# First norm of the first pair: x kept in SBUF and overwritten by w, its statistics moved into the row phase of the weight fold

**Profiler page.** One profiled execution on the slowest core, in us unless ns is written; L12 is line 12 of the kernel. 1 busy time (PEld: TensorE's weight loads), 2 busy tenths in 40 slices (PEclk: granted clock), 3 DMA queues, 4 the chain that ended last, 5 costly groups with the idle time before them and its releaser, 6 DMA issues.

```text
span 2864.0 us, 42980 instructions; the slowest of 8 cores (2833.2 to 2864.0 us)
## 1 busy us (share of the span) xinstructions
PE 2622.3 (92%) x11747; PEld 1167.3 (41%) x11984; DVE 1877.4 (66%) x2654; ACT 908.2 (32%) x1487; POOL 938.3 (33%) x783
## 2 busy tenths in 40 slices
PE   5869989899999987988988999999999999899999
PEld 2324434344444432433433444444444444344444
DVE  0458697756778569645783568785667856853553
ACT  2235313125211132522541442312521114332441
POOL 3004363413211234345563323341321123433334
PEclk9979999999999998999998999999999999999999
DMA  9958989653344575488659545465343355349118
GB/s 159 199 201 194 214 205 226 205 170 110 125 129 129 197 174 152 130 233 208 162 131 272 166 133 151 155 183 177 107 128 129 123 189 164 119 131 252 56 58 252
DMA packets 216311, 472.67 MB, mean 165 GB/s; under 512 B 19984, under 2 KB 56848, under 8 KB 215568
## 3 DMA queue, kind: packets, MB, share of 16 engines
q1 hardware_dynamic: 185248, 413.27, 45.5%
q0 software_dynamic: 30832, 56.63, 12.9%
HBM read 391.71 MB, written 134.74 MB: 184 GB/s over the span
## 4 chain that ended last, share of the span: by engine, by line
PE 61%; DVE 15%; DMA 10%; issue 7%; POOL 3%; ACT 2%; SPq 2%; DVEq 1%; POOLq 0%; ACTq 0%
PE pb L312 60%; DVE ring L666 3%; DVE e L666 2%; DVE s L666 2%; DMA y<-s 2%; DMA f_d<-dw_d 2%; DMA c_x<-s 1%; DMA s<-c_x 1%; DVE hfa L666 1%; DMA c_w<-e 1%; PE pb L350 1%; DVE xn2b L666 1%; DMA ring<-dw_fgu 1%; DVE s L903 1%; DMA ring<-dw_fd 1%
## 5 line engine op out<-in xcount | busy, mean ns | idle before, releaser
L312 PE MATMUL pb<-u,ring 128*128 128x512 bf16 x4390 | 997.9, 381 | 48.4 <-DVE ring L666 18.7
L312 PEld LDWEIGHTS pb<-u,ring 128*128 128x128 bf16 x4480 | 437.1, 98 | 587.9 <-issue 73.8
L666 DVE TENSOR_TENSOR s<-pb,s 128x512 f32<-128x512 f32 x608 | 412.0, 688 | 333.2 <-PE pb L312 291.2
L312 PE MATMUL pb<-xn,ring 128*128 128x512 bf16 x1756 | 389.7, 380 | 23.4 <-DVE xn L666 18.0
L312 PE MATMUL pb<-xn2a,ring 128*128 128x512 bf16 x1319 | 312.0, 393 | 51.5 <-DVE s L666 36.0
L666 DVE TENSOR_TENSOR ring<-ring 128x1024 bf16<-128x1024 bf16 (+1 forms) x360 | 340.2, 948 | 26.3 <-DVE e L666 2.9
L1430 POOL TENSOR_TENSOR s<-s 128x512 f32<-128x512 f32 x144 | 188.5, 1310 | 476.5 <-ACT s L1131 241.2
L1129 ACT ACTIVATE s<-pb 128x512 f32<-128x512 f32 x320 | 189.4, 596 | 449.2 <-PE pb L312 417.0
L312 PE MATMUL pb<-xn2b,ring 128*128 128x512 bf16 x1316 | 298.3, 382 | 16.0 <-DVE s L666 8.7
L1430 POOL TENSOR_TENSOR ch<-s 128x512 bf16<-128x512 f32 x96 | 142.1, 1487 | 505.5 <-DVE s L666 442.2
L312 PEld LDWEIGHTS pb<-xn,ring 128*128 128x128 bf16 x1792 | 175.1, 98 | 236.2 <-issue 27.8
(11 more groups left out here) (126 smaller groups left out, 2283.8 us busy)
## 6 DMA issues: line engine op xcount, KB each, us to landing
s<-c_x SPq DMA_DIRECT2D x146, 256.0 KB, 6.0
ring<-cw_bc SPq DMA_DIRECT2D x48, 768.0 KB, 4.2
c_x<-s SPq DMA_DIRECT2D x128, 256.0 KB, 5.3
ring<-cw_o SPq DMA_DIRECT2D x32, 768.0 KB, 5.6
ring<-cw_bc SPq DMA_DIRECT2D x48, 512.0 KB, 4.5
e<-x SPq DMA_DIRECT2D x86, 256.0 KB, 4.7
ring<-cw_a SPq DMA_DIRECT2D x24, 768.0 KB, 4.1
ring<-cw_fgu SPq DMA_DIRECT2D x24, 768.0 KB, 4.4
```

The source lines that it names most:

```text
L312: return t.matmul(out, lhsT, rhs, start=start, stop=stop, skip_group_check=True)
L666: return v.tensor_tensor(out, a, b, op)
```

**Starting point.**

| | us |
|---|---|
| median of 3 runs | 2933.08 |
| lowest and highest run | 2873.74, 3184.54 |
| the profiled execution's own time | 2865.59 |
| its span, core 2 (slowest of 8; fastest 2833.2) | 2864.0 |
| PE busy in the span | 2622.3 (92%) |
| DVE, ACT, POOL busy | 1877.4, 908.2, 938.3 |
| PE busy in 20 to 60 of the span | 26.87 of 40 |
| PE busy in 80 to 120 | 39.78 of 40 |
| PE busy in 120 to 160 | 20.71 of 40 |
| PE busy in 180 to 200 | 5.37 of 20 |

**Reference program.**

```python
def block(x):                                   # x: (8, 4096, 1024) f32, one sequence per core
    w  = layernorm(x)                           # eps 1e-5
    xn = w * rsqrt(mean(w * w) + 1e-6) * norm_w
    u  = (xn @ in_w.T + in_b) * sigmoid(xn @ gate_w.T + gate_b)
    b, c, d = u @ b_w.T + b_b, u @ c_w.T + c_b, u @ d_w.T + d_b
    hs = scan(h = a * h + b)                    # along the sequence, a = sigmoid(-a_log)
    x1 = x + w + (c * hs + d) @ out_w.T + out_b # w is the residual inside the layer
    z  = layernorm(x1)
    return x1 + (silu(z @ wg.T) * (z @ wu.T)) @ wd.T
```

**Patch.** x of the first pair is loaded once, 16 tiles, each into a place of its own: half 0 into the second weight ring buffer (`RG[:, 1]`) and `E[:, 3]`, half 1 into scratch tiles. `ln1_keep` takes the place of `ln1_tile` for n < 2 and writes w over x, with two tiles of E as temporaries. The row phase uses banks 0 to 6; the statistics of half 0 stand in it after rows 7 and 9, and the eighth group of the first slice becomes the first of 25 later groups (n = 0, into bank 1). The statistics of half 1 stand after groups n = 5 and n = 7. On VectorE the eight `ln1_keep(0, f)` come ahead of the evictions of the first slice. On the queue of GpSimd the raw weights of unit 0 and unit 1 come after the last slice of d_w, and those of unit 1 wait until w of half 0 is stored. The stores are in another order.

```diff
+    f_xu = at("f_xu", U_O + 50 * KB, [3, L], F32)
+    f_xc = at("f_xc", CH_O + 54 * KB, [L], F32)
+    RGF = RG.bitcast(F32)
...
-                for b in range(8):
+                for b in range(7):
                     it, mh = b // 2, b % 2
                     x = mm(pb[b][:], f_d[:, 0, k, 128 * it:128 * (it + 1)],
                            f_out[:, k, 512 * mh:512 * (mh + 1)], k == 0, k == 15)
                     if k == 15:
                         x.then_inc(p_fold, 1)
+                if k == 7:
+                    for f in range(8):
+                        ln1_sum(0, 0, f)
+                if k == 9:
+                    ln1_squares(0, 0)
 
             t.wait_ge(v_ob, 3)
             t.wait_ge(a_fe, 1)
@@ -529,30 +537,29 @@
                     x = mm(pb[0][:, 2 * f:2 * f + 2], f_out[:, k, 128 * f:128 * (f + 1)],
                            s_db[:, :, k], k == 0, k == 15)
             x.then_inc(p_ob, 1)
-            t.wait_ge(v_fe, 4)
-            for f in range(8):
-                ln1_sum(0, 0, f)
-            for g in range(24):
-                s, b = 1 + g // 8, g % 8
+            for n in range(25):
+                s, b = (n + 7) // 8, (n + 7) % 8
                 it, mh = b // 2, b % 2
                 if b == 0:
                     t.wait_ge(m_d[s % 2], 16 * ((s + 1) // 2))
-                if g == 0:
+                if n == 6:
                     t.wait_ge(v_ob, 5)
-                if g >= 7:
-                    t.wait_ge(a_fe, 4 + g - 6)
-                elif g % 2 == 0:
-                    t.wait_ge(a_fe, g // 2 + 1)
+                elif n == 7:
+                    t.wait_ge(v_fe, 4)
+                elif n > 7:
+                    t.wait_ge(a_fe, 4 + n - 7)
+                elif n % 2 == 0:
+                    t.wait_ge(v_fe, n // 2 + 1)
+                else:
+                    t.wait_ge(a_fe, (n + 1) // 2 + 1)
                 for k in range(16):
-                    x = mm(pb[g % 7][:], f_d[:, s % 2, k, 128 * it:128 * (it + 1)],
+                    x = mm(pb[(n + 1) % 7][:], f_d[:, s % 2, k, 128 * it:128 * (it + 1)],
                            f_out[:, k, 512 * mh:512 * (mh + 1)], k == 0, k == 15)
                 x.then_inc(p_fold, 1)
-                if g == 0:
-                    ln1_squares(0, 0)
-                if g == 15:
+                if n == 5:
                     for f in range(8):
                         ln1_sum(0, 1, f)
-                if g == 16:
+                if n == 7:
                     ln1_squares(0, 1)
             t.wait_ge(a_fe, 4 + 24)
...
             e.wait_ge(m_os, 64)
+            if tile >= 5:
+                for b in range(2):
+                    e.wait_ge(m_ws[b], 128)
...
-        return (E[:, 3], E[:, 4], S[:, 9])[j % 3], m_x[j % 3], 16 * (j // 3 + 1)
+        j = 16 * (n - 2) + 8 * second + f
+        return (E[:, 3], E[:, 4], S[:, 9])[j % 3], m_x[j % 3], (64, 64, 128)[j % 3] + 16 * (j // 3 + 1)
+
+    def x_keep(n, f):
+
+        if n == 0:
+            return RGF[:, 1, f] if f < 7 else E[:, 3]
+        if f < 4:
+            return S[:, (5, 8, 6, 9)[f]]
+        return f_xu[:, f - 4] if f < 7 else f_xc
...
+        def ln1_keep(n, f):
+            x, t = x_keep(n, f), E[:, 5 + f % 2]
+            c = 8 * n + f + 1
+            if f == 0:
+                v.wait_ge(a_ln1, 4 * (n + 1))
+                v.wait_ge(a_sq1, 8 * (n + 1))
+            tt(t, x, E[:, 2], ALU.subtract).then_inc(v_sub, 1)
+            v.wait_ge(v_sub, c)
+            v.scalar_tensor_tensor(XN[:, f % 4, (0, 1, 3, 5)[2 * n + f // 4]], t, nw[:, f:f + 1], E[:, 0],
+                                   ALU.mult, ALU.mult).then_inc(v_xs, 1)
+            v.wait_ge(v_xs, c)
+            tt(t, t, E[:, 1], ALU.mult).then_inc(v_tr, 1)
+            v.wait_ge(v_tr, c)
+            tt(x, t, x, ALU.add).then_inc(v_w, 1)
             if n == 1 and f >= 4:
-                v.wait_ge(v_xs, 8 * n + f + 1)
                 moving_w(XN, f - 4, v_xn)
...
+            ln1_mean(0)
+            ln1_var(0)
+            for f in range(8):
+                ln1_keep(0, f)
+            for b in (1, 3, 5):
                 evict(b)
...
+            evict(7)
+            sums_o(0)
             sums_od(0)
-            ln1_var(0)
-            sums_o(0)
-            for f in range(8):
-                ln1_tile(0, f)
+            ln1_mean(1)
+            ln1_var(1)
             sums_o(1)
             sums_od(1)
+            for f in range(8):
+                ln1_keep(1, f)
             sums_o(2)
             sums_od(2)
-            ln1_mean(1)
+            assemble(0)
             sums_o(3)
-            ln1_var(1)
-            for f in range(4):
-                ln1_tile(1, f)
-            assemble(0)
-            for f in range(4, 8):
-                ln1_tile(1, f)
             sums_od(3)
...
+            if n < 2:
+                x = x_keep(n, f)
+                if f == 0 and n == 1:
+                    s.wait_ge(m_x[2], 128)
+                elif f % 4 == 0 and n == 0:
+                    s.wait_ge(m_x[f // 4], 64)
+            else:
+                x, m, c = x_buf(n, 0, f)
+                s.wait_ge(m, c)
...
             for f in range(8):
                 ln1_first(0, f, 0)
+            s.wait_ge(v_ones, 2)
+            ln1_chain(0)
             for b in (0, 2, 4, 6):
                 evict(0, b)
-            s.wait_ge(v_ones, 2)
             copies(0)
-            ln1_chain(0)
+            for f in range(8):
+                ln1_first(1, f, 0)
             for b in range(8):
                 evict(1, b)
+            ln1_chain(1)
             copies(1)
-            for b in range(3):
+            for b in range(8):
                 evict(2, b)
-            for f in range(4):
-                ln1_first(1, f, 0)
-            evict(2, 3)
-            for f in range(4, 8):
-                ln1_first(1, f, 0)
-            evict(2, 4)
             copies(2)
-            for b in range(5, 8):
-                evict(2, b)
-            evict(3, 0)
+            for b in range(4):
+                evict(3, b)
             copies(3)
-            ln1_chain(1)
-            for b in range(1, 8):
+            for b in range(4, 8):
                 evict(3, b)
...
         g_.wait_ge(p_fold, 8)
         g_.dma_start(f_d[:, 0], dw_d[2].rearrange("k p c -> p k c")).then_inc(m_d[0], 16)
-        raw(0)
-        raw(1)
         g_.wait_ge(p_fold, 16)
         g_.dma_start(f_d[:, 1], dw_d[3].rearrange("k p c -> p k c")).then_inc(m_d[1], 16)
+        raw(0)
+        for b in range(2):
+            g_.wait_ge(m_ws[b], 64)
+        raw(1)
...
+            if n < 2:
+                q_.dma_start(x_keep(n, f), xt(d_x, f, 0, n)).then_inc(m_x[2 if n else f // 4], 16)
+                return
...
         for f in range(8):
             load_x(0, 0, f)
-        for f in range(3):
-            load_x(0, 1, f)
-        store_od(0)
-        store_o(0)
+        for f in range(4):
+            store_w(0, f)
         for f in range(8):
+            load_x(1, 0, f)
+        for f in range(4, 8):
             store_w(0, f)
-            if f + 3 < 8:
-                load_x(0, 1, f + 3)
-            else:
-                load_x(1, 0, f - 5)
-        store_o(1)
-        for f in range(3, 8):
-            load_x(1, 0, f)
-        for f in range(3):
-            load_x(1, 1, f)
-        store_od(1)
+        for q in range(2):
+            store_o(q)
+            store_od(q)
+        for b in range(2):
+            q_.wait_ge(m_ws[b], 64)
+        for f in range(8):
+            store_w(1, f)
         store_o(2)
         store_od(2)
+        save(0, False)
         store_o(3)
-        for f in range(8):
-            store_w(1, f)
-            if f + 3 < 8:
-                load_x(1, 1, f + 3)
-        save(0, False)
         store_od(3)
```

More of the change, by code:

```diff
@@ L639, in x_buf @@
     def x_buf(n, second, f):
-        j = 16 * n + 8 * second + f
-        return (E[:, 3], E[:, 4], S[:, 9])[j % 3], m_x[j % 3], 16 * (j // 3 + 1)
+        j = 16 * (n - 2) + 8 * second + f
[6 more added lines that the diff above has]
+        return f_xu[:, f - 4] if f < 7 else f_xc
     def XB(n, f):
@@ L744, in ln1_tile @@
                                    ALU.mult, ALU.mult).then_inc(v_xs, 1)
-            if n < 2:
-                v.wait_ge(v_xs, 8 * n + f + 1)
-                tt(w, w, E[:, 1], ALU.mult).then_inc(v_tr, 1)
-                v.wait_ge(v_tr, 8 * n + f + 1)
-                tt(w, w, x, ALU.add).then_inc(v_w, 1)
+        def ln1_keep(n, f):
[12 more added lines that the diff above has]
+            tt(x, t, x, ALU.add).then_inc(v_w, 1)
             if n == 1 and f >= 4:
-                v.wait_ge(v_xs, 8 * n + f + 1)
                 moving_w(XN, f - 4, v_xn)
@@ L1058, in evict @@
                 v.wait_ge(p_fold, b + 1)
-                v.tensor_copy(dst, pb[b][:].rearrange("p (q c) -> p q c", q=4)).then_inc(v_fe, 1)
+                v.tensor_copy(dst, pb[1 if b == 7 else b][:].rearrange("p (q c) -> p q c", q=4)).then_inc(v_fe, 1)
```

(42 more changed lines are left out.)

**Forecast.** The start of stage A was taken to count: 84.5 + 86.6 + 3.5 gives 174.6 us, with 2.5 of stall about 177, 26 us earlier; from 2873.7 that gives 2848 us, range 2824 to 2896.

**Effect.** New time over old: 0.9875, so faster.

| | before | after |
|---|---|---|
| median of the runs, us | 2871.27 | 2836.16 |
| lowest, us | 2866.32 | 2831.54 |
| span of the profiled core, us | 2864.0 | 2834.1 |
| median span of the eight cores, us | 2853.5 | 2824.1 |
| start of stage A, median of the eight cores, us | 202.8 | 172.5 |

In some executions the cores of one die, or of both, show a lower granted clock and the time is some per cent longer: the medians of the table are of all executions, the ratios leave such ones out, and stage A is read from the undisturbed die where the profiled execution was one. The ratio of the times is 0.9875, 95% interval 0.9832 to 0.9918: the kernel is about 1.25% faster. Stage A starts 30.3 us earlier and the median span is 29.4 us shorter, so the gain is made in the fold and next to nothing is given back behind it.

A forecast was written before the change was run, and what follows sets the result against it.

The forecast's parts named there:

- The new wait: Before the later groups: TensorE waits for bank 1's eviction, made after eight keep tiles, and gives back 14 us.
- The start of the later groups: In the fold: TensorE starts group n = 0 at about 84.5 us, not after the bias product at 70.0.
- From variance to first tile: Half 0's norm on VectorE: 4.75 us from variance to first tile, then 3.07 us a tile, eight ending near 84.
- The groups: TensorE's 25 later groups at 3.46 us each, 86.6 us, plus 3.5 us for the second half's statistics.
- A stall of 2.5 us for the slices of d_w: Later groups: slices land 28 us after issue and just fit their use at about 119 and 147; 2.5 us allowed.
- Half 1's norm on VectorE: Second half's norm, 8 tiles and four sums, from about 125 to near 157 us, no longer last before stage A.
- The reason given: In the fold before stage A: the change removes 4 MB of reloads and the waits for w's two buffers.
- the starting value: Whole kernel before the change: undisturbed time of 2873.7 us, from which the forecast gain was taken.

**Why the prediction was right.**

The forecast was a stage A that starts 26 us earlier and a kernel that takes 2848 us, 0.9% less. Measured were 30.3 us (202.8 to 172.5, medians of eight cores) and 2836.16 us; the ratio is 0.9875 (0.9832 to 0.9918).

**The main cause.** In the kernel before, a tile of half 0's norm could not write w until the store of two tiles earlier had landed, and that store stood in one queue with those of the folded weights; x of half 1 stood behind it in turn. VectorE's waits for these stores (in total, times, longest) and the queue at that time, kernel before, core 2:

```profile
DVE e L666 <- DMA c_w<-e: 28.9, 4, 20.0
```

```profile
76.09 5.29 SPq L1798 DMA_DIRECT2D cw_o<-f_od  x4
81.54 17.17 SPq L1805 DMA_DIRECT2D cw_o<-f_o  x1
98.81 0.59 SPq L1680 DMA_DIRECT2D c_w<-e  x1
```

The first tile was done at 86.8 us. Its store was issued at 98.8, 12.0 us later, as the queue was held by the folded weights', and landed 11.0 us after that; the third tile, which needs its buffer, began at 109.9. Half 0's w ended at 137.4, half 1's x was asked for from 131.8 on, and TensorE lost 22 us at half 1's statistics and 18 ahead of stage A.

The changed kernel gives each tile of x a place of its own and writes w over it, so no tile waits for a store. The gain does not stand without this: with the changed kernel as it is, but w written into two buffers again, stage A starts at 205.4 us instead of 172.5 and the kernel takes 1.0028 times the time of the one before. In that run x still came early and half 1's statistics caused no stop, so the early x by itself is not enough. How much of the 30.3 us early x and w in place give each was not separated, as no run has w in place with x late, or early x in an order made for two buffers.

The rivals, one by one. With 4 MB of loads of x put back as idle traffic from 73 us on, stage A starts at 176.1, 3.6 us later; so the bytes behind the row phase are a small part. In the row phase itself the bytes were not tested: there the kernel before asked for three more tiles of x, and the row phase ended 4.4 us later. The kernel before with the first folded weights' stores behind w's has stage A at 206.0 and a ratio of 1.0012, as VectorE then waited 27.8 us for the folded weights' stores instead. The places of the statistics are a part of the gain but not the whole: with half 1's as late as before stage A starts at 185.2, 12.7 us later, with half 0's behind the row phase at 181.6, 9.1 later, both with w written in place, and each still faster than before. The raw weights, moved behind the last slice of d_w in GpSimd's queue, were not tested alone.

**The new wait, forecast at 14 us.** TensorE waits for bank 1, whose eviction VectorE makes behind eight tiles of 3.07 us: it waited 14.29 us. That the number fits so well is in part luck: both of its ends came some 5.7 us sooner than forecast (64.4 for 70.0, 78.7 for 84.5). With the evictions moved up behind the third tile the first group starts right behind the bias product, and stage A at 163.5 us, 9.0 earlier: the wait was a true loss in a change that gains, and a part of it is still to be had.

**The start of the later groups, forecast at 84.5 us, came at 78.7.** This is the term that was off most. The forecast took the arrival of rows from the trace before, with row 9 ending at 52.5 and the variance at 55; it ended at 46.7 and the variance stood at 48.6, as the rows' weights landed sooner. TensorE waited for them up to the last pair of rows in both kernels (1.47 us before, 1.63 after), so their landing set the pace; one matmul fewer per row is worth only 0.43 us in that pair. The row phase and the bias product ended at 64.4 instead of 70.0 (64.7 and 69.1 in the medians of eight cores). Why the weights came sooner was not tested: three tiles of x fewer, 0.79 MB asked for before 36 us, are some 4.6 us at the 170 GB/s moved there, an estimate. From variance to first tile (4.81 us, forecast 4.75) and the tile itself were right.

**The groups, forecast at 86.6 us and 3.5 for statistics.** The two are 90.1 together. They took 91.9 us from 78.7, with 2.1 us of it from the lower clock behind the wait, which was not in the sum.

**A stall of 2.5 us for the slices of d_w** did not come: the last two landed in 26.0 and 26.2 us, and no group waited for one. Stage A waited 2.38 us, but for ScalarE's evictions, which had waited for stores of the folded weights. That this fills the place of the 2.5 is chance.

**Half 1's norm on VectorE**, forecast from 125 to 157, ran from 118.7 to 150.4: 32 us as forecast, and no longer last.

**The reason given.** The prediction listed "4 MB of reloads and the waits for w's two buffers" side by side. The second weighs far more: with w in two buffers again stage A comes 32.9 us later, with the 4 MB back behind the row phase 3.6 us; the reloads in the row phase, which the forecast left out of its sum, may be worth some 4 us more. The size came out near because the forecast was built from the new schedule and not from a value for each part removed.

**The 12 us between 2848 and 2836.** About 4 are the earlier stage A (30.3 us instead of 26) and 2.4 the starting value (2873.7 for a measured 2871.27). The other 5 were not traced to a stage.

**What to carry to other kernels.**

When a tile waits for a store of the tile two before, look at what else stands in that store's queue: the wait holds the queue's time as well as the store's own, here 12.0 us and 11.0 us where stores of w landed in 2.7 us in the median. Reordering the queue passed the wait on here, from w (28.9 to 12.3 us) to the folded weights (8.2 to 27.8). Writing the result over its input, where SBUF has room for the stage, takes the tile off the queue altogether. Where an engine has both a long elementwise stage and the evictions that free banks for TensorE, put the evictions where their banks are full: three evictions behind eight tiles instead of behind three cost 9 us of start.

**What the runs showed of the hardware.**

- The issue of a DMA can hold its queue far longer than usual. The store of f_o took 17.17 us to issue at 81.5 us in the kernel before, against 0.33 us at 166.3, and four loads of x took 16.11 us in the run with extra traffic; each time loads of GpSimd's queue were on their way, a slice of d_w at first (until 89.2 and 143.2 us) and raw weights behind it, and in the first case four stores of folded weights had just been issued. The Trainium skill, "DMA: Bandwidth & Descriptors", section "Issuing engines are not separate DMA queues", says that DMAs started by different engines run on the same 16 DMA engines and interleave; a slow issue on one queue beside transfers of the other fits that, but no run here takes those transfers away. The Trainium skill, in the same section, calls the time to initiate a DMA usually small beside the DMA; at 17.17 us, where all of it took at most 27.2 us to land, it was not.
- Behind a long wait TensorE runs slower for a while. The windows of the changed kernel, core 5 (busy time and count of each engine, granted clock, share and rate of the DMA):

```profile
65.00:78.00 13.00, 0.00 (x0) 0.00 (x0) 11.71 (x18) 0.00 (x0) 0.00 (x0) 0.53 0.88 257
78.70:82.70 4.00, 4.00 (x10) 1.40 (x11) 1.42 (x5) 4.00 (x9) 0.00 (x0) 0.50 0.23 88
82.70:101.00 18.30, 18.30 (x86) 8.27 (x85) 3.10 (x5) 6.51 (x12) 1.15 (x1) 1.00 0.74 134
```

  Idle from 64.4 to 78.7, TensorE began at a granted clock of 0.50, which is 1.2 GHz, with ten matmuls in 4.00 us, and went on at 1.00, 2.4 GHz, with 86 in 18.30. Six groups took 22.89 us where 272 matmuls later took 58.87, which is 20.8 us for 96: the wait cost 2.1 us more than its length. The Trainium skill, "TensorE: Matmul & The Clock Gate", section "Wait — 56ns, not 53.3ns?", gives 426.7 ns for a cold matmul of 512 columns and 215.7 ns for a warm one. The trace agrees: at 426.7 ns a stretch of 4.00 us holds nine matmuls and a part of the tenth, and ten were counted, and 58.87 us for 272 are 216 ns each.
